# A drain after every vector, scalar and GpSimd instruction, in place of drains where a hazard tracker finds an overlap

**Profile.** How to read it: one execution, slowest core, us unless ns; L and a number is a source line. 1 busy time by engine, 2 the same in 40 slices (tenths; PEclk the granted TensorE clock), 3 DMA queues, 4 the chain that set the end, 5 groups by cost and what they waited for, 6 DMA issues and landing times.

```text
span 2784.1 us, 21892 instructions; the slowest of 8 cores (2768.3 to 2784.1 us)
## 1 busy us (share of the span) xinstructions
PE 1066.7 (38%) x5040; PEld 492.9 (18%) x5040; DVE 1308.4 (47%) x2523; ACT 694.7 (25%) x908; POOL 286.8 (10%) x308
## 2 busy tenths in 40 slices
PE   0002333143326312222222222365646466654655
PEld 0001111011112111111111111122212122221222
DVE  2105666556660144444444444278158517814761
ACT  1000222122221122121111212255145305513540
POOL 0000000000000000000000000034023203412331
PEclk9999566566667655555555555589779779977987
DMA  7991000110003200000000000355345335533543
GB/s 112 118 112 54 0 0 0 14 17 1 0 0 72 51 1 0 1 0 0 1 0 0 0 0 0 65 106 111 94 99 115 91 97 108 114 95 93 113 92 102
DMA packets 211198, 142.74 MB, mean 51 GB/s; under 512 B 143840, under 2 KB 192992, under 8 KB 210560
## 3 DMA queue, kind: packets, MB, share of 16 engines
q1 hardware_dynamic: 185856, 97.24, 13.0%
q0 software_dynamic: 25216, 44.11, 12.1%
HBM read 139.25 MB, written 25.17 MB: 59 GB/s over the span
## 4 chain that ended last, share of the span: by engine, by line
DVE 38%; PE 17%; ACT 11%; DMA 10%; issue 9%; DVEq 5%; another core or an unknown queue 4%; ACTq 2%; POOLq 2%; SPq 1%; PEldq 1%; PEld 0%
DVE g L299 22%; PE PA L284 12%; DVE xnr L299 7%; DVE stat L299 4%; ACT g L294 4%; DVE st L299 4%; ACT L294 4%; DVEq L104 3%; DMA g<-xm 3%; PE PT L289 3%; PE PB L284 2%; ACT sm L294 2%; POOLq L131 2%; DMA xr<-xm 2%
## 5 line engine op out<-in xcount | busy, mean ns | idle before, releaser
L294 ACT ACTIVATE g<-g 128x512 f32<-128x512 int32 (+2 forms) x448 | 306.6, 703 | 659.7 <-DVEq L131 646.4
L284 PE MATMUL PA<-sm,g 128*128 128x512 bf16 x1024 | 275.2, 415 | 314.2 <-DMA g<-g 226.6
L284 PE MATMUL PA<-g 128*128 128x512 bf16 (+1 forms) x1024 | 269.1, 426 | 256.3 <-DVEq L131 217.9
L289 PE MATMUL PT<-cI,xnr 128*128 128x128 bf16 (+1 forms) x528 | 65.5, 302 | 635.6 <-DVEq L131 628.1
L284 PE MATMUL PB<-g,sm 128*128 128x512 bf16 x1024 | 265.8, 407 | 99.5 <-DMA sm<-w1b 97.6
L299 DVE TENSOR_TENSOR g<-g 128x512 f32<-128x512 f32 x288 | 207.8, 722 | 159.6 <-POOLq L131 124.5
L299 POOL TENSOR_TENSOR g<-g 128x512 f32<-128x512 f32 x160 | 203.9, 1274 | 619.0 <-ACTq L131 501.1
L294 ACT ACT_TABLE_LOAD x82 | 105.2, 1283 | 566.0 <-DVEq L131 423.4
L299 DVE TENSOR_SCALAR g<-g 128x512 int32<-128x512 int32 (+2 forms) x257 | 186.4, 725 | 37.9 <-DMA g<-b2r 8.3
L299 DVE TENSOR_REDUCE st<-sm 128x16 f32<-128x1024 f32 (+1 forms) x66 | 80.5, 1220 | 231.2 <-ACTq L131 218.6
L299 DVE TENSOR_SCALAR xnr<-sm,st 128x64 bf16<-128x64 f32 (+1 forms) x528 | 165.8, 314 | 43.5 <-issue 3.1
(11 more groups left out here) (59 smaller groups left out, 947.6 us busy)
## 6 DMA issues: line engine op xcount, KB each, us to landing
sm<-w1b SPq DMA_DIRECT2D x128, 256.0 KB, 3.5
sm<-w2b SPq DMA_DIRECT2D x256, 128.0 KB, 3.0
g<-g POOLq DMA_DIRECT2D x128, 128.0 KB, 2.5
xr<-xm SPq DMA_DIRECT2D x16, 512.0 KB, 6.5
w1b<-w POOLq DMA_DIRECT2D x1, 8192.0 KB, 100.9
w2b<-w POOLq DMA_DIRECT2D x1, 8192.0 KB, 179.6
g<-xm SPq DMA_DIRECT2D x32, 256.0 KB
out<-g SPq DMA_DIRECT2D x32, 256.0 KB, 2.2
```

The costliest lines, as they stand in the source:

```text
L284: h.matmul(o, a, b, start=st, stop=sp), waits=waits, inc=inc)
L289: h.transpose(o, i, d), waits=waits, inc=inc)
L294: h.activation(o, i, f, bias=b, scale=s), waits=waits, inc=inc,
```

**Timings so far.**

| what | value |
|---|---|
| time, median of 3 runs | 2794.36 us (2788.04 to 2800.61) |
| profiled execution: its own time, span of its slowest core | 2785.89 us, 2784.1 us |
| busy: PE, PEld, DVE, ACT, POOL | 1066.7, 492.9, 1308.4, 694.7, 286.8 us |
| chain that ended last: DVE, PE, ACT, DMA, issue, DVEq | 38%, 17%, 11%, 10%, 9%, 5% |
| instructions: DVE, ACT, POOL | 2523, 908, 308 |
| granted TensorE clock, mean of each die | 0.716, 0.717 |

**Task.**

```python
def reference(x, ...):                     # x: 4 x 4096 x 1024, 16 heads of 64
    xn = _layernorm(x)
    return x + attn(xn) + ffn(xn)

def attn(x):                               # K = 17
    q = _ln(silu(x @ Wq).reshape(B, L, H, D)); kv = silu(x @ Wkv)
    k = _ln(kv[..., :C].reshape(B, L, H, D));  v = kv[..., C:]
    wp = silu(x @ Wwin + bwin)
    width = sigmoid(wp[..., :H]) * 8 + 0.5;    sharp = sigmoid(wp[..., H:]) * 9.5 + 0.5
    scores = q . k[l - 8 .. l + 8] * D ** -0.5
    soft_mask = sigmoid((width[..., None] - rel) * sharp[..., None])
    a = softmax(scores - (1.0 - soft_mask) * 10000.0)
    return silu((sum_w a[..., w] * v[l - 8 + w]) @ Wout)

def ffn(x):                                # 1024 -> 4096 -> 1024
    h = float2fix(x @ w1 + b1, 8)          # round to multiples of 2**-8
    h = float2fix(interp(h, 33 points of the exact GELU on [-4, 4]), 8)
    return float2fix(h @ w2 + b2, 8)
```

**Patch.** The hazard tracker (`_span`, the lists `wr`, the arguments `reads` and `writes`) is taken out. In its place replay puts a drain behind every instruction of VectorE, ScalarE and GpSimd that is no DMA; where the instruction raises a semaphore the drain raises it, as before. One GpSimd addition at the end of stage E calls emit itself instead of vo, with the same operands and waits.

```diff
-def _span(ap):
-    es = _ESIZE.get(ap.tensor.dtype, 4)
-    off = ap.offset
-    ext = sum((int(n) - 1) * int(s) for (s, n) in ap.ap)
-    return (ap.tensor.name, off * es, (off + ext + 1) * es)
...
-    def emit(self, eng, fn, waits=(), inc=None, k=1, is_dma=False, raw=False,
-             reads=(), writes=()):
+    def emit(self, eng, fn, waits=(), inc=None, k=1, is_dma=False, raw=False):
...
-        if eng in ("vector", "scalar", "gpsimd") and not is_dma:
-            spans = [_span(a) for a in list(reads) + list(writes)]
-            wrs = self.wr[eng]
-            hit = any(nm == wn and lo < whi and wlo < hi
-                      for (nm, lo, hi) in spans for (wn, wlo, whi) in wrs)
-            if hit:
-                self.ops[eng].append(((), lambda h: h.drain(fusable=False),
-                                      None, 1, True))
-                wrs.clear()
-            if inc is not None:
-                self.wr[eng] = []
-            else:
-                wrs.extend(_span(a) for a in writes)
         self.ops[eng].append((w, fn, inc, k, is_dma))
...
                         ins = fn(h)
-                        if inc is not None:
-                            if not is_dma and eng in ("vector", "scalar",
-                                                      "gpsimd"):
+                        if eng in ("vector", "scalar", "gpsimd") and not is_dma:
+                            if inc is not None:
                                 h.drain(fusable=False).then_inc(inc.h, k)
                             else:
-                                ins.then_inc(inc.h, k)
+                                h.drain(fusable=False)
+                        elif inc is not None:
+                            ins.then_inc(inc.h, k)
...
-                    vo("gpsimd", "tensor_tensor", a_t, a_t, x_t, ALU.add,
-                       waits=[(dS, dxe), (sS, sat)], inc=sG)
+                    K.emit("gpsimd", lambda h, a=a_t, x=x_t:
+                           h.tensor_tensor(a, a, x, ALU.add),
+                           waits=[(dS, dxe), (sS, sat)], inc=sG)
```

More of the change, by code:

```diff
@@ L66, in xlate @@
         return out
-_ESIZE = {mybir.dt.float32: 4, mybir.dt.bfloat16: 2, mybir.dt.int32: 4,
-          mybir.dt.float16: 2, mybir.dt.int8: 1, mybir.dt.uint8: 1}
-def _span(ap):
-    es = _ESIZE.get(ap.tensor.dtype, 4)
-    off = ap.offset
-    ext = sum((int(n) - 1) * int(s) for (s, n) in ap.ap)
-    return (ap.tensor.name, off * es, (off + ext + 1) * es)
 class Sched:
@@ L82, in __init__ @@
         self.ops = {e: [] for e in ENGS}
-        self.wr = {e: [] for e in ENGS}
         self.stopped = False
-    def emit(self, eng, fn, waits=(), inc=None, k=1, is_dma=False, raw=False,
-             reads=(), writes=()):
+    def emit(self, eng, fn, waits=(), inc=None, k=1, is_dma=False, raw=False):
         if self.stopped:
@@ L291, in act @@
         def act(eng, outap, inap, func, bias=0.0, scale=1.0, waits=(), inc=None):
-            rd = [inap] + ([bias] if isinstance(bias, bass.AP) else [])
             K.emit(eng, lambda h, o=outap, i=inap, f=func, b=bias, s=scale:
-                   h.activation(o, i, f, bias=b, scale=s), waits=waits, inc=inc,
-                   reads=rd, writes=[outap])
+                   h.activation(o, i, f, bias=b, scale=s), waits=waits, inc=inc)
         def vo(eng, name, *args, waits=(), inc=None, raw=False, **kw):
-            rd = [a for a in args[1:] if isinstance(a, bass.AP)]
             K.emit(eng, lambda h, a=args, k2=kw, n=name: getattr(h, n)(*a, **k2),
-                   waits=waits, inc=inc, raw=raw, reads=rd, writes=[args[0]])
+                   waits=waits, inc=inc, raw=raw)
         def vspace():
```

**Outcome.** The edit cost 1.9% of the run time.

| what | before | after |
|---|---|---|
| time, median of 8 runs each | 2791.25 us (2788.04 to 2800.61) | 2843.74 us (2840.88 to 2851.02) |
| ratio, 95% interval | 1 | 1.0189 (1.0173 to 1.0204) |
| profiled execution: its own time, span of its slowest core | 2785.89 us, 2784.1 us | 2844.15 us, 2842.6 us |
| granted TensorE clock, mean of each die | 0.716, 0.717 | 0.715, 0.714 |

The kernel became 52.5 us slower. The clock is the same, and so is the number of compute instructions on every engine (2523, 908 and 308 on DVE, ACT and POOL), so the time has to be found between the instructions, or in instructions that take longer.

A forecast was written before the change was run, and what follows sets the result against it. VectorE was taken to set the pace where the change acts, through chains of small dependent instructions. New drains in q and k, attention, window tiles and stage A sum to about 41 us, feed-forward 0, giving 2835 us, range 2816 to 2852.

The forecast's parts named there:

- The count of drains: VectorE: same-tile writes are drained already; new are four drains a head norm, three a head group, one a window tile.
- The price of one: Where VectorE is the chain: a new drain swaps a 0.08 us overlap for a 0.08 us gap, 0.16 to 0.18 us.
- q and k together: Head norms of q and k: 128 new drains over 32 tiles, all on VectorE's chain, some 21 us.
- the attention: Attention's 32 head groups: three new VectorE drains each, 96 in all, 15 us.
- the window stage: The 16 window tiles: one new drain each, 2.5 us.
- stage A: Start and layer norm: two new drains a tile, mostly hidden behind its loads, 2 us.
- the term for the feed-forward: Feed-forward: VectorE and GpSimd gain no drains; ScalarE's 85 are off the path, results needed two chunks later: 0 us.
- The strongest way to end not slower: Feed-forward: ScalarE's drains delay GpSimd's subtraction, the mask operation stops waiting, 73 us off, near 2762 us; given little.

**Why the prediction was right, and what it missed.**

The forecast was 2835 us, 41 us more than the 2794 us it started from, with a range of 2816 to 2852 us; measured were 2843.74 us against 2791.25 us, 52.5 us more (1.0189, 1.0173 to 1.0204). The direction, the place and the price of most of the loss were foreseen; that the time still fell inside the range with one term missing is owed to the width of the range.

The main cause. The kernel is slower in the main because VectorE's instructions that used to start in the tail of the one ahead, 280 on a core, are now held until that one has ended. With a drain behind every VectorE instruction and nothing else changed, the kernel took 1.0175 (1.0154 to 1.0197) of the time before; q, k, window and attention stages grew by as much as with the whole change.

The count of drains. The forecast said that the tracker's spans count the partition stride, that operations which write one tile were drained already, and that four drains a head norm, three a head group and one a window tile are new. The traces bear it out: a run of 16 normalisations of one tile takes 6.20 us in the median before and after, while the 229 scratch copies, which had 0.2 us of idle time ahead of them in total, now have 18.1 us. On a core 280 VectorE instructions started before the one ahead had ended, where the forecast's drains add up to 272, and none does now; on ScalarE it is 88, where the forecast counted 85.

The price of one, forecast as 0.16 to 0.18 us. Measured were 0.17 us between a reduction and a multiplication (2.44 to 2.61 us from that reduction to the next), 0.18 us around a scratch copy behind a reduction (1.56 to 1.74 us), and 0.22 us around one behind a reciprocal (434.14 to 434.55 us before, 444.02 to 444.65 us after). q and k together grew by 22.6 us where 21 were forecast, the attention by 16.6 for 15, the window stage by 3.2 for 2.5, stage A by 3.9 for 2: the terms were right and each a little small, 5.8 us in all. A second drain right behind the first added only 0.05 us, so 0.17 us is not what each drain costs by itself: 0.08 us of it is the overlap that the first one takes away, the rest the gap that now lies behind the end, and no run splits that gap further. The Trainium skill, page "VectorE: DVE Perf Modes", section "The DRAIN you can't avoid", says of the wait for the pipeline behind a Vector instruction that a next one that is not held "starts earlier"; the trace agrees, with starts 0.08 us ahead of the end.

The step that failed is the term for the feed-forward, 0 us, on the ground that VectorE needs ScalarE's results only two chunks later (a section has 32 chunks of the first weight matrix, each with the GELU). The parts of the sections with these chunks grew by 8.4 us together, and with ScalarE's drains alone, VectorE as before, by 9.5 us, for 1.0044 (1.0026 to 1.0063) of the time. The semaphores do leave two chunks of slack, but there is a second way back to VectorE that no semaphore shows. For each chunk VectorE's mask operation (a bitwise AND) is followed by four operations of ScalarE and a subtraction of GpSimd. That subtraction starts shortly before the next chunk's mask operation, and the mask operation, 0.43 us when it runs clear, then ends 0.28 to 0.29 us after the subtraction. So mask operation, ScalarE, subtraction and next mask operation make a ring: 2.94 us from the mask operation's end to the subtraction, 1.26 us of subtraction and 0.28 us make 4.48 us, and the median time from one chunk to the next, the pitch, is 4.49 us. The tracker had a drain between ScalarE's first two operations in only one chunk of three, where their results lie in one tile; there the lag from mask operation to subtraction was 3.12 us already. With a drain in all of them the median lag is 3.12 us in all three kinds of chunk and the median pitch 4.66 us. The mean pitch rose by only 0.08 us (4.50 to 4.58 us), since a third of the chunks had the longer lag before and the ring does not bind every chunk. That the ring sets the pitch was shown by moving a ScalarE operation of 0.63 us off it, with nothing left out: the pitch went from 4.66 to 3.98 us, these parts of the sections from 628.3 to 570.5 us, and the changed kernel, drains and all, from 1.0189 to 1.0025 (1.0006 to 1.0044) of the time before. The Trainium skill, page "SBUF — State Buffer", section "SBUF: two separate sides", says that VectorE and GpSimd share a pair of ports as an exclusive lock that the first to start holds for its whole instruction, and that VectorE competes for it only in some forms of operation. These traces agree, in both orders: where the subtraction started first, the mask operation ended 0.28 to 0.29 us after it in 838 of 850 cases after the change; where the mask operation started first, it took 0.43 us and the subtraction waited, with an end 1.12 to 1.17 us after the mask operation's. That it is ports which they share, no run here shows.

The strongest way to end not slower was named as the mask operation coming clear of the subtraction because GpSimd starts later. It looked at the right place with the wrong sign: a later subtraction does not clear the mask operation, it makes it wait longer, since the mask operation is released by the subtraction's end (mean 0.98 to 1.06 us over the cores). An earlier subtraction shortened that wait: with ScalarE's operation moved the mean was 0.61 us.

Some 2 us more went into the rest of the feed-forward and the output projection; between the cores of one execution that stretch scatters by 6 us (359.7 to 365.6 us before), and no run separates it.

**What to carry to other kernels.**

Before drains are added, count those that are there: an instruction that starts inside the tail of the one ahead has none, one that starts 0.07 to 0.08 us behind it may have one, and only the first kind has an overlap to lose. "The consumer comes two steps later" clears an engine from the path only if nothing but semaphores ties it to the consumer's engine; when one operation's mean is over twice its quickest and it always ends a fixed time after another engine's instruction, follow that tie as one follows a semaphore. Such a ring is shortened by ordering: do first what the other engine waits for, and put the work that it does not need behind it.

**What the runs showed of the hardware.**

A second drain right behind a first one on VectorE added 0.05 us; where one instruction used to start in the tail of another, a drain costs 0.17 to 0.22 us, as the overlap goes. On ScalarE one new drain between two operations of 512 columns lengthened the row of three from 1.85 to 2.03 us. A VectorE operation of 0.43 us took 1.18 to 1.36 us beside a GpSimd subtraction that started 0.19 to 0.37 us ahead of it, and ended 0.28 to 0.29 us after that subtraction in every steady stretch shown; where it started first, by 0.10 us, it kept its 0.43 us and the subtraction took 1.46 us in place of 1.26 us.
